# Turning the rounded activations by DMA, and repacing the weights of a three-stage block

## The diff under test

- Rounded tiles of both feed-forwards, all but the first three, are turned by a transposing DMA that SyncE begins (`turn_xq`), into four buffers (`xqT`) instead of two; the turns on TensorE and the copies out of PSUM go away for them. One `y` buffer is used instead of two.
- GpSimd begins the transfers of `x` and `wf`, and the stores of the feed-forwards' results.
- The sums of |W| are split between VectorE and ScalarE.
- `W` is rounded in 32 pieces, all chunks of the first column half and then all of the second; the first three tiles go through each half together.
- The output projection walks column block by column block, 16 token tiles each, with eight tiles open instead of six; the loads of `wo`, of the rounded weight and of `x` wait for its progress.
- The second feed-forward begins with two tiles at once (four halves), and the last tile's result leaves in three stores.

```diff
-NX = (5, 4)
+NX = (5, 7)
...
+def ffn_seq(f, j, h):
+
+
+    return j + 3 * h if f == 0 and j < 3 else 2 * j + h
+
+
+def ffn_bank(f, j, h):
+
+    n = ffn_seq(f, j, h)
+    if f == 1 or n < 6:
+        return n % 4
+    return (2, 0, 1)[(n - 6) % 3]
+
+
+def ffn_free(f, j, h):
+
+    n = ffn_seq(f, j, h)
+    return n - 2 if f == 0 and n >= 7 else 32 * f + n - 3
+
+
+def ffn_done(f, j):
+
+    return 32 * f + ffn_seq(f, j, 1) + 1
...
-    wq1 = [at("wq%d" % c, D, BF16, 4 * c) for c in range(KD)]
+    M.wqh = [[at("wq%d_%d" % (h, c), 1024, BF16, wq_kb(h, c)) for c in range(KD)] for h in range(2)]
     x1 = [at("x%d" % i, D, F32, 132 + 8 * i) for i in range(5)]
-    y1 = [at("y%d" % i, D, F32, 180 + 8 * i) for i in range(2)]
+    y1 = at("y", D, F32, 180)
     xq1 = at("xq", D, BF16, 196)
     M.zn = at("zn", D, BF16, 200)
-    xqT1 = [at("xqT%d" % i, D, BF16, 172 + 4 * i) for i in range(2)]
+    xqT1 = [at("xqT%d" % i, D, BF16, kb) for i, kb in enumerate((172, 176, 188, 192))]
...
 def wo_tile(n):
 
-    return (n, 0) if n < 16 else ((n - 16) // 3, 1 + (n - 16) % 3)
+    return n % NTL, n // NTL
+
+
+def turned(f, j):
+
+    return 16 * (13 * f + j + 1 - 3 * (1 - f))
+
+
+def wf_half(M, h, c):
+    return M.wf[c][:, half(h)]
+
+
+def load_x(eng, M, S, f, j):
+    src = M.xN if f == 0 else M.s_x2
+    s = j % NX[f]
+    if j >= NX[f]:
+        eng.wait_ge(S.x_st[f][s], 16 * (j // NX[f]))
+        if f == 0:
+            eng.wait_ge(S.zn_done, j - NX[f] + 1)
+    if f == 1:
+        wait_x2(eng, S, j)
+    eng.dma_start(out=M.x[f][s][:], in_=src[rows(j), :]).then_inc(S.x_in[f][s], 16)
+
+
+def store_x(eng, M, S, f, j):
+    dst = M.s_x1 if f == 0 else M.OUT
+    eng.wait_ge(S.ev_pair, ffn_done(f, j))
+    s = j % NX[f]
+    eng.dma_start(out=dst[rows(j), :], in_=M.x[f][s][:]).then_inc(S.x_st[f][s], 16)
...
+    def turn_xq(f, j):
+        sp.wait_ge(S.xq_done, 16 * f + j + 1)
+        k = len(M.xqT[f])
+        if j >= k:
+            sp.wait_ge(S.mm_pair, ffn_done(f, j - k))
+        out = M.xqT[f][j % k][:].rearrange("p (c t) -> p c t", t=128)
+        sp.dma_start(out=out, in_=M.xq[f][:], transpose=True).then_inc(S.xq_turned, 16)
+
+    sp.dma_start(out=M.vecs[:, 0:NVEC], in_=M.vec).then_inc(S.vec_in, 16)
+    for k in range(2 * KD):
+        h, c = divmod(k, KD)
+        sp.wait_ge(S.wqd, k + 1)
+        sp.dma_start(out=M.s_wq[rows(c), half(h)], in_=M.wqh[h][c][:]).then_inc(S.wq_st, 16)
+        if k == 27:
+            turn_xq(0, 3)
+    for j in range(4, NTL):
+        turn_xq(0, j)
...
-        if n in (42, 45):
-            j = 0 if n == 42 else 1
-            sp.wait_ge(S.wo_mm, 40)
-            wait_x2(sp, S, j)
-            load_x(1, j)
+        if n in (57, 60, 63):
+            turn_xq(1, (n - 57) // 3)
         if 1 <= n < 61:
             load_xs(n + 3)
-    sp.wait_ge(S.wo_mm, 64)
-    for j in (2, 3):
-        wait_x2(sp, S, j)
-        load_x(1, j)
-    for j in range(NTL):
-        store_x(1, j)
-        if j + 4 < NTL:
-            wait_x2(sp, S, j + 4)
-            sp.wait_ge(S.x_st[1][j % 4], 16 * (j // 4 + 1))
-            load_x(1, j + 4)
-    for i in range(4):
-        sp.wait_ge(S.x_st[1][i], 64)
-    sp.wait_ge(S.wq_st, 16 * KD)
+    for j in range(3, NTL):
+        turn_xq(1, j)
+    s = 15 % NX[1]
+    for k, (a, b) in enumerate(((0, 1024), (1024, 1536), (1536, 2048))):
+        sp.wait_ge(S.ev_pair, 63 + k)
+        sp.dma_start(out=M.OUT[rows(15), a:b], in_=M.x[1][s][:, a:b]).then_inc(S.last_st, 16)
+    sp.wait_ge(S.last_st, 48)
...
+    load_x(po, M, S, 0, 0)
+    load_x(po, M, S, 0, 1)
+    for c in range(KD):
+        po.dma_start(out=M.wf[c][:], in_=M.WfT[rows(c), :]).then_inc(S.wf_in[c], 16)
+        if c == 3:
+            load_x(po, M, S, 0, 2)
+    load_x(po, M, S, 0, 3)
+    load_x(po, M, S, 0, 4)
+    po.wait_ge(S.wqd, 2 * KD)
     load_wp(0)
-    po.wait_ge(S.xq_done, NTL)
-    for b in (1, 2, 3):
-        load_wp(b)
+    for j in range(NTL):
+        store_x(po, M, S, 0, j)
+        if j + NX[0] < NTL:
+            load_x(po, M, S, 0, j + NX[0])
+        if j == 13:
+            po.wait_ge(S.xq_turned, turned(0, 15))
+            load_wp(1)
+            load_wp(2)
+        if j == 14:
+            load_wp(3)
...
-    po.dma_start(out=M.wo[1][:], in_=M.WO[1]).then_inc(S.wo_in[1], 16)
-    po.wait_ge(S.g_out, 2 * KH)
-    for k in (2, 3):
-        po.dma_start(out=M.wo[k][:], in_=M.WO[k]).then_inc(S.wo_in[k], 16)
-    po.wait_ge(S.wq_st, 16 * KD)
-    for c in range(5):
+        po.dma_start(out=M.wr[c][:], in_=M.s_wq[rows(c), :]).then_inc(S.wr_in[c], 16)
+
+    for i in range(4):
+        po.wait_ge(S.xs_in[i], 16)
+    for k in (1, 2, 3):
+        for i in range(4):
+            po.wait_ge(S.wo_ev, 4 * (k - 1) + i)
+            o = slice(i * 2560, (i + 1) * 2560)
+            po.dma_start(out=M.wo[k][:, o], in_=M.WO[k][:, o]).then_inc(S.wo_in[k], 16)
+    po.wait_ge(S.wq_st, 32 * KD)
+    for c in range(9):
+        po.wait_ge(S.wo_ev, 14 + 2 * c)
+        if c == 5:
+            po.wait_ge(S.wo_mm, 16)
         load_wr(c)
-    po.wait_ge(S.wo_mm, 16)
-    for c in range(5, 9):
+    po.wait_ge(S.wo_mm, 48)
+    for j in range(4):
+        load_x(po, M, S, 1, j)
+    po.wait_ge(S.wo_mm, 56)
+    for c in range(9, KD):
         load_wr(c)
-    po.wait_ge(S.wo_mm, 40)
-    for c in range(9, 14):
-        load_wr(c)
+        if c == 11:
+            load_x(po, M, S, 1, 4)
     po.wait_ge(S.wo_mm, 64)
-    load_wr(14)
-    load_wr(15)
+    for j in (5, 6):
+        load_x(po, M, S, 1, j)
+    for j in range(NTL - 1):
+        store_x(po, M, S, 1, j)
+        if j + NX[1] < NTL:
+            load_x(po, M, S, 1, j + NX[1])
...
+    def first_tiles(h, tiles, chunks):
+
+        for c in chunks:
+            pe.wait_ge(S.wqd, KD * h + c + 1)
+            for j in tiles:
+                ffn_mm(0, j, h, c, 0)
+                mm = ffn_mm(0, j, h, c, 1)
+                if c == KD - 1:
+                    mm.then_inc(S.mm_pair, 1)
+
+    def ramp():
+
+        pe.wait_ge(S.xq_turned, turned(1, 1))
         for c in range(KD):
-            t = pe.transpose(M.ptr[c // 8][:, (c % 8) * 128:(c % 8 + 1) * 128],
-                             M.xq[f][:, c * 128:(c + 1) * 128], M.ident[:])
-            if c % 8 == 7:
-                t.then_inc(S.tx_pe, 1)
+            pe.wait_ge(S.wr_in[c], 16)
+            for j in range(2):
+                for h in range(2):
+                    if c == 0:
+                        pe.wait_ge(S.wo_ev, 58 + 4 * j + 2 * h)
+                    ffn_mm(1, j, h, c, 0)
+                    mm = ffn_mm(1, j, h, c, 1)
+                    if c == KD - 1:
+                        mm.then_inc(S.mm_pair, 1)
+
+    def ffn_half(f, j, h):
+        pe.wait_ge(S.xq_turned, turned(f, j))
+        pe.wait_ge(S.ev_pair, ffn_free(f, j, h))
+        if f == 1 and j == NTL - 1 and h == 1:
+            for q in range(2):
+                for c in range(KD):
+                    mm = ffn_mm(f, j, h, c, q)
+                mm.then_inc(S.mm_pair, 1)
+        else:
+            for c in range(KD):
+                ffn_mm(f, j, h, c, 0)
+                mm = ffn_mm(f, j, h, c, 1)
+            mm.then_inc(S.mm_pair, 1)
...
+    pe.wait_ge(S.tx_cp, 3)
+    first_tiles(0, range(3), range(KD))
+    for j in range(3):
+        if j > 0:
+            pe.wait_ge(S.ev_pair, j)
+        first_tiles(1, (j,), range(2))
+    first_tiles(1, range(3), range(2, KD))
+    for j in range(3, NTL):
+        ffn_half(0, j, 0)
+        if j == 3:
+            flip_zn(0)
+        if j == 4:
+            flip_zn(2)
+        ffn_half(0, j, 1)
+        flip_zn(1 if j == 3 else j - 1)
...
-    for n in range(6):
-        pe.wait_ge(S.gt_ev, 78 if n < 4 else 79)
+    for n in range(8):
+        pe.wait_ge(S.gt_ev, 77 + n // 2)
         for c in range(10):
             wo_mm(n, c)
     pe.wait_ge(S.wo0_in[1], 16)
     pe.wait_ge(S.g_out, 39)
-    for n in range(6):
+    for n in range(8):
         for c in range(10, KH):
             wo_mm(n, c)
-    for n in range(6, 64):
+    pe.wait_ge(S.g_out, 40)
+    for n in range(8, 64):
         tb, os = wo_tile(n)
-        if n == 8:
-            pe.wait_ge(S.g_out, 40)
-        if 16 <= n < 19:
-            pe.wait_ge(S.wo_in[os], 16)
-        pe.wait_ge(S.wo_ev, n - 5)
+        if n in (16, 32, 48):
+            pe.wait_ge(S.wo_in[os], 64)
+        pe.wait_ge(S.wo_ev, n - 7)
         for c in range(KH):
             wo_mm(n, c)
-        if n == 54:
-            pe.wait_ge(S.gt_ev, 80)
-            flip_xq(1, 0)
-        if n == 60:
-            pe.wait_ge(S.tx_ev, 34)
-            flip_xq(1, 1)
-
-    pe.wait_ge(S.wo_ev, 64)
-    ramp(1)
-    for j in range(1, NTL):
-        if j > 1:
-            ffn_pair(1, j, 0)
-        if j + 1 < NTL:
-            pe.wait_ge(S.tx_ev, 32 + 2 * j + 2)
-            flip_xq(1, j + 1)
-        ffn_pair(1, j, 1)
+
+    ramp()
+    for j in range(2, NTL):
+        ffn_half(1, j, 0)
+        ffn_half(1, j, 1)
...
+    def sum_abs(c):
```

(301 more changed lines are left out.)

145 lines of the change are left out of this document (53 added, 92 removed).

## The program it belongs to

```python
# x: (8, 2048, 2048), one (2048, 2048) sequence per core; hidden width 2560
x = x + 0.5 * ffn(layernorm(x), W)            # first feed-forward
x = x + recurrent(layernorm(x), ...)          # recurrent block
x = x + 0.5 * ffn(layernorm(x), W)            # second feed-forward, same W

def ffn(x, weight):
    alpha = max(mean(|weight|), 1e-8)
    w_q = clip(round(weight / alpha), -1, 1)
    beta = max(max(|x|, axis=-1) / 127, 1e-8)         # one per token
    x_q = clip(round(x / beta), -127, 127)
    return einsum('bsi,oi->bso', x_q, w_q) * alpha * beta

def recurrent(x):
    left = gelu(x @ Wl + bl)
    u = causal_conv4(x @ Wr + br)
    r, i = sigmoid(u @ Wa + ba), sigmoid(u @ Wi + bi)
    log_a = -8 * softplus(-lam) * r
    h_t = exp(log_a) * h_(t-1) + sqrt(1 - exp(2 log_a)) * i * u    # scan over time
    return (left * h) @ Wo + bo
```

## Where the time went without the edit

| | before |
|---|---|
| time, median of 3 runs | 2143.78 us (2142.84 to 2145.02) |
| time of the profiled execution | 2141.57 us |
| its span in the trace | 2140.0 us |
| TensorE busy (matmul) | 2012.3 us, 94% |
| VectorE busy | 850.4 us, 40% |
| ScalarE busy | 748.1 us, 35% |
| chain that ended last, by TensorE | 91% |
| granted TensorE clock, 8 cores | 0.989 to 0.992 |

### One profiled run, no edit

The page is one execution under the profiler, slowest core; times in us unless marked ns, Lnnn a source line. Parts: engine busy times, 40 slices in busy tenths (PEclk is TensorE's granted clock), DMA queues, the critical chain, the costliest instruction groups (busy, mean ns, idle before and its releaser), DMA issues.

```text
span 2140.0 us, 24223 instructions; the slowest of 8 cores (2136.0 to 2140.0 us)
## 1 busy us (share of the span) xinstructions
PE 2012.3 (94%) x9663; PEld 936.7 (44%) x9858; DVE 850.4 (40%) x920; ACT 748.1 (35%) x658; POOL 58.2 (3%) x103
## 2 busy tenths in 40 slices
PE   0599999999999999999999999999995999989998
PEld 0245554444444444444444444444442444434444
DVE  7776653444430000044433333334420211436673
ACT  1677764333321111244444444444430000113321
POOL 0000000000000000000000000000000000000000
PEclk9999999999999999999999999999997999999999
DMA  9643343555559773122223131313259636333341
GB/s 312 260 147 150 126 109 69 75 77 73 74 88 158 127 118 69 50 44 61 53 52 66 39 69 35 70 37 67 47 85 216 203 127 207 119 133 138 138 158 79
DMA packets 52240, 231.33 MB, mean 108 GB/s; under 512 B 5792, under 2 KB 5920, under 8 KB 36640
## 3 DMA queue, kind: packets, MB, share of 16 engines
q0 software_dynamic: 13968, 82.84, 24.3%
q1 hardware_dynamic: 38160, 146.92, 19.2%
HBM read 218.21 MB, written 85.98 MB: 142 GB/s over the span
## 4 chain that ended last, share of the span: by engine, by line
PE 91%; DMA 3%; DVE 3%; issue 1%; ACT 1%; another core or an unknown queue 1%; SPq 0%; DVEq 0%; ACTq 0%
PE pp L473 32%; PE pp L455 26%; PE pp L395 19%; PE pp L483 11%; DMA xs<-s_x 2%; DMA wf<-WfT 1%; PE pp L378 1%; PE pp L386 1%; DVE wf L800 1%; DVE wsum L761 1%; ACT wq L608 0%; SPq L238 0%; DVE bst L699 0%; DVE sm L707 0%
## 5 line engine op out<-in xcount | busy, mean ns | idle before, releaser
L473 PE MATMUL pp<-u,wgt 128*128 128x512 bf16 x3136 | 687.5, 379 | 3.4
L455 PE MATMUL pp<-znT,wp 128*128 128x512 bf16 x2508 | 550.0, 379 | 2.7
L473 PEld LDWEIGHTS pp<-u,wgt 128*128 128x128 bf16 x3200 | 313.1, 98 | 377.6
L455 PEld LDWEIGHTS pp<-znT,wp 128*128 128x128 bf16 x2560 | 250.4, 98 | 301.5
L395 PE MATMUL pp<-wq,xqT 128*128 128x512 bf16 x995 | 228.7, 383 | 15.5 <-ACT wq L608 14.0
L395 PE MATMUL pp<-wr,xqqT 128*128 128x512 bf16 x1000 | 222.7, 381 | 2.6 <-DVE xs L856 1.2
L840 DVE TENSOR_SCALAR ge<-ge 128x1024 f32<-128x1024 f32 x40 | 27.8, 695 | 404.6 <-ACT ge L659 404.6
L395 PEld LDWEIGHTS pp<-wq,xqT 128*128 128x128 bf16 x1024 | 98.9, 99 | 132.9 <-issue 23.7
L483 PE MATMUL pp<-wo,gatA 128*128 128x512 bf16 x627 | 142.4, 387 | 15.4 <-DVE xs L856 13.9
L842 DVE SCALAR_TENSOR_TENSOR ti<-ti,u 128x1024 f32<-128x1024 f32 x40 | 49.0, 1226 | 268.1 <-ACT ti L664 268.1
L395 PEld LDWEIGHTS pp<-wr,xqqT 128*128 128x128 bf16 x1024 | 100.1, 98 | 120.3 <-issue 4.1
(11 more groups left out here) (86 smaller groups left out, 1291.8 us busy)
## 6 DMA issues: line engine op xcount, KB each, us to landing
wgt<-WG POOLq DMA_DIRECT2D x20, 1280.0 KB, 11.5
wp<-WP POOLq DMA_DIRECT2D x40, 512.0 KB, 8.0
x<-xN SPq DMA_DIRECT2D x16, 1024.0 KB, 6.2
wf<-WfT SPq DMA_DIRECT2D x16, 1024.0 KB, 30.8
s_x<-x SPq DMA_DIRECT2D x16, 1024.0 KB, 4.6
s_x<-vbo POOLq DMA_DIRECT2D x16, 1024.0 KB, 15.0
xs<-s_x SPq DMA_DIRECT2D x64, 256.0 KB, 3.9
s_x<-xs SPq DMA_DIRECT2D x64, 256.0 KB, 2.6
```

The source lines that it names most:

```text
L455: mm = pe.matmul(M.pp[n % 4][:, q * 512:(q + 1) * 512], M.wp[b % 4][:, i * 128:(i + 1) * 128], M.znT[:, o:o + 512], start=(i == 0), stop=( ...
L473: mm = pe.matmul(M.pp[m % 4][:, q * 512:(q + 1) * 512], M.wgt[b % 2][:, k:k + 128], M.u[c][:, o:o + 512], start=(c == 0), stop=(c == KH - 1))
```

## Expected

TensorE, busy for 94% of the span, was taken to bound the kernel. Gains of 28 + 18 + 10 + 26 + 2 = 84 us, with 4 us given back for stalls, made 2064 us, range 2040 to 2095 us.

## Timing with the edit

New time over old: 0.9761, so faster.

The kernel after takes 2092.11 us, the median, against 2143.78 us: the ratio is 0.9761, 95% interval 0.9744 to 0.9778, that is 51.7 us less. The profiled execution took 2094.31 us, its slowest core 2092.8 us. The cores now lie further apart, from 2072.8 to 2092.8 us; before, from 2136.0 to 2140.0 us. The time is that of the slowest; the mean of the eight fell by 54.0 us, from 2138.4 to 2084.4.

The account below looks back on a forecast made before the run.

Parts of the forecast that it names:

- The output projection's term (28 us): Output projection: 28 of 34 us of eviction waits and slow restarts come back with paced weight loads and eight open tiles.
- The turns' term (26 us): Tile turns on TensorE: 0.89 us each, and 29 of 32 leave TensorE, 26 us less.
- The start, said to move little: Start: little gain, because with half the sums on ScalarE the weight's arrival, near 62 us, takes over from 64.5 us.
- that wait goes, with about 4 us of slow clock: First feed-forward: rounding by column halves removes TensorE's 14.0 us wait for rounded weight and about 4 us of slow clock.
- 4 for stalls: Given back: 4 us for stalls where the fourth to sixth tiles meet the first three's unfinished normalisation.
- and its restart, 10 us together, go too: Second feed-forward: TensorE's 7.4 us wait and the restart after it disappear, 10 us together.
- the split last store: End of the kernel: splitting the last store may give 2 us.
- The rival, a turn by DMA of 18 us: Slow DMA turns, 18 us each against 13.8 us of matmuls, add 113 us over 27 tiles: 2177 us; chance of slower 0.08.

## Looking back

### Why the prediction was right in its direction and range, and 28 us too low

The forecast was 2064 us, the measured time 2092.1 us against 2143.8 us before, 3 us inside the slow end of the forecast's range of 2040 to 2095 us. Two of its terms, the waits in the first and in the second feed-forward, came out at next to nothing, net, on the slowest core. By the spans 47.2 us of 80 were gained. Reckoned by stage, with the turns at 12.5 us in each feed-forward, 12 us are missing in the first feed-forward, 14 in the second, 6 in the output projection and 1 at the start.

**The main cause of the gain.** Two things make the kernel faster: waits taken out of the output projection, and turns taken off TensorE. The output projection shortened by 23.6 us, from 311.1 to 287.5 us, because TensorE's waits for evictions fell from 23.9 to 3.2 us. With the paced weight loads alone, put into the old kernel, the time fell by 19 us (15 to 24), and the stage by 18.0 us on the mean of the eight cores. With only the pacing taken out of the new kernel, so that the column-block order and the eight open tiles stayed, the stage was 18.0 us shorter than in the old kernel too; with both it is 24.5 us shorter. The two remedies take out largely the same waits. The turns are worth 0.89 us each: with 14 tiles of the second feed-forward turned by DMA and nothing else changed, the old kernel took 13.5 us less (10 to 17), where 14 times 0.89 is 12.5 us; the rest fits a wait that fell from 7.4 to 4.3 us. 28 turns left the two feed-forwards and 2 the output projection; one of the 28, the third tile's, is still made on TensorE, but before that engine has matmuls to do.

**The output projection's term (28 us) was right in mechanism and too large.** The stage gave 23.6 us, 1.8 of it by two turns. The forecast put it on pacing and eight open tiles together, and that holds: pacing alone, or the new order with eight open tiles alone, leaves about 10 us of waits. A part came back at the stage's end, where TensorE waited 5.9 us for the first turns by DMA.

**The turns' term (26 us) was right** where it was measured alone, for 14 turns of the second feed-forward; the first feed-forward's 14 are reckoned at the same price. The start, said to move little, grew by 1.4 us: the weight's last piece came at 65.9 us, not near 62 as the forecast had it.

**The step that failed first: "that wait goes, with about 4 us of slow clock", 18 us less 4 for stalls, in the first feed-forward.** The waits for rounded weight did go, from 14.0 to 2.8 us. But 4.2 of the 14.0 us stood before the stage's first matmul, where the 2.8 us still stand, so that only 9.8 us were to be had in the stage. The slow running did not go: what is left of the stage after its matmuls, its turns of both kinds and its waits is 5.9 us before and 5.5 us after, by subtraction. And new waits came, so that beside the turns the stage gained 1.6 us, not 14. With three tiles going through both halves together, the first is stored only after all three have finished. The sixth tile's load begins at 125 us, and TensorE then waits 9.1 us at one place and runs slowly after it: 32 matmuls in 8.86 us instead of 7.07. The forecast named this stall and gave it 4 us; the stage's waits other than for rounded weight grew from 2.8 to 11.4 us. It also lies deeper than one load: with the sixth tile normalised and rounded from values that needed no new load, that wait fell to 3.6 us on the slowest core, and a wait of 4.7 us for the same tile's turn took its place, with the kernel no faster. What would remove it stays open.

**The step that failed second: the second feed-forward's wait "and its restart, 10 us together, go too".** They were replaced. On the slowest core TensorE waits 5.9 us for the first two turns (counted with the output projection above), 3.2 us for the last evictions and 5.6 us for a later turn; beside the turns the stage lost 1.6 us, although the split last store gave its 2 us: from the last matmul to the end it is 5.9 us before and 3.7 us after. The column-block order finishes no row of `x` before the last sixteen tiles, so the loads of `x`, seven chunks of rounded weight and the first turns all fall into the last seventy microseconds of the output projection. With those seven chunks left out, the first turn took 2.6 to 4.2 us to issue on the eight cores, against 12.8 to 15.2 us with them, and TensorE entered the stage without a wait on all of them. The kernel's time fell by only some 7 us, which the intervals do not part from nothing; other cores lost time elsewhere, one 10.5 us to evictions and another 7.6 us to a later turn. The forecast reckoned with one core; the cores' times now differ by 20 us instead of 4, and the slowest counts. But that is the smaller part of the miss: the mean core gained 54.0 us of the 80, and the quickest, at 2072.8 us, was still 9 us above the forecast.

**The rival, a turn by DMA of 18 us, longer than a tile's 13.8 us of matmuls, did not come about.** In the second feed-forward a turn lands in 4.2 us at the least, 7.3 us in the middle and 20.0 us at the most on the slowest core. With four buffers only the late ones are seen, as the waits of 5.9 and 5.6 us.

The transfers of `x` and `wf` begun by GpSimd, the split sums of |W| and the rounding by column halves were not run alone; what each is worth is not shown.

### What to carry to other kernels

Count what a moved operation holds the busiest engine for, and expect that back: the turns gave about 0.89 us each. Before counting a wait as gone, follow the buffers one stage further: here tiles that finish together free their buffers together, and an order that ends all rows last puts every following load in the same stretch. When a wait is counted as a gain, check on which side of the stage's first matmul it stands. And when cores begin to differ, forecast the slowest of eight, not one.

### What the runs showed of the hardware

How long a turn by DMA takes depends on what else is moving: the first turn of the second feed-forward took 12.8 to 15.2 us to issue on the eight cores, and 2.6 to 4.2 us when seven late loads of weight were left out. The tile view of the second feed-forward's turned tiles, after (issue times in ns, then landing):

```profile
L293 SPq DMA_TRANSPOSE xqqT<-xqq x16: 1877/4900/14667, 1823.4 to 2064.1; - x16
...
DMA to landing us min/median/max: 4.2/7.3/20.0
```

SyncE's queue is held while it issues the turn, 1.9 to 14.7 us here, and what stands behind it in program order waits: after the turn issued from 1823.43 to 1838.10 us the next load began at 1838.19 us. The page's count of packets under 512 B rose from 5792 to 66544, which over 29 turns is 2095 a turn, about 250 B each for a 512 KB tile; in the old kernel with 14 turns by DMA it is 34912, or 2080 a turn more. At 4.2 us the quickest turn moves 125 GB/s, and at 7.3 us the middle one 72 GB/s. The Trainium skill, page "DMA: Bandwidth & Descriptors", section "Latency and other measured facts", gives an effective 261 GB/s for transposing transfers with a non-contiguous middle dimension, measured on one kernel. This case's turns, one at a time and from issue to landing, beside other traffic, are well below that. For what a turn costs here, the measurement decides.
